# A mixture-of-experts stage with the normalising pass moved behind the next tile's first low part, first weights requested at another point, and one GELU ahead of the loops

**Profile.** How to read it: one execution, slowest core, us unless ns; L and a number is a source line. 1 busy time by engine, 2 the same in 40 slices (tenths; PEclk the granted TensorE clock), 3 DMA queues, 4 the chain that set the end, 5 groups by cost and what they waited for, 6 DMA issues and landing times. The chain is left out here.

```text
span 1295.0 us, 18219 instructions
## 1 busy us (share of the span) xinstructions
PE 1094.1 (84%) x5797; PEld 864.5 (67%) x5798; DVE 619.4 (48%) x1376; ACT 462.6 (36%) x866; POOL 134.6 (10%) x149
## 2 busy tenths in 40 slices
PE   1888964799989899880699999979999999995699
PEld 1334734688978788770577888867878878783474
DVE  8776646556656475554632222322433434247325
ACT  3975412355436354530223333331121212112543
POOL 3000001222232222226000000000000000001000
PEclk9899986899999899995799999989999999997999
DMA  3000073756668685734301424641322303003031
GB/s 110 1 2 1 1 268 112 269 185 241 239 231 330 231 315 209 254 118 138 131 1 65 163 96 164 227 139 66 98 105 65 138 32 105 1 1 134 7 133 58
DMA packets 79379, 167.81 MB, mean 130 GB/s; under 512 B 5808, under 2 KB 22624, under 8 KB 78816
## 3 DMA queue, kind: packets, MB, share of 16 engines
q1 hardware_dynamic: 72368, 149.58, 32.5%
q0 software_dynamic: 3360, 11.01, 2.7%
q10 hardware_dynamic: 3600, 6.56, 1.3%
HBM read 137.50 MB, written 29.62 MB: 129 GB/s over the span
## 5 line engine op out<-in xcount | busy, mean ns | idle before, releaser
L970 PE MATMUL ps_h<-rowsT,w_sb 128*128 128x128 f32 x1536 | 184.4, 283 | 15.8 <-DMA w_sb<-in_L_ffn_w 14.8
L970 PEld LDWEIGHTS ps_h<-rowsT,w_sb 128*128 128x128 f32 x1536 | 183.4, 200 | 19.6 <-issue 17.9
L102 PE MATMUL ps_y<-w_hl,hT_hl 128*128 128x512 f32 x576 | 142.2, 403 | 15.9 <-DVE hT_hl L1052 15.7
L102 PEld LDWEIGHTS ps_y<-w_hl,hT_hl 128*128 128x128 f32 x576 | 107.5, 190 | 44.5 <-DVE hT_hl L1052 20.2
L1117 PE MATMUL ps_a<-hw,countT 128*128 128x512 f32 x512 | 123.0, 392 | 6.2 <-DVE hw L1602 6.2
L1117 PEld LDWEIGHTS ps_a<-hw,countT 128*128 128x128 f32 x512 | 95.8, 188 | 28.5 <-issue 6.0
L102 PE MATMUL ps<-meanT,w_hl 128*128 128x512 f32 x384 | 94.3, 395 | 4.6 <-DVE w_hl L1426 4.6
L102 PE MATMUL ps<-xnT,w_hl 128*128 128x512 f32 x384 | 92.3, 389 | 0.0
L1575 ACT ACTIVATE z<-z,gate 128x512 f32<-128x512 f32 x32 | 23.2, 725 | 190.5 <-DVE z L1611 190.5
L102 PEld LDWEIGHTS ps<-meanT,w_hl 128*128 128x128 f32 x384 | 73.4, 192 | 20.4 <-DVE w_hl L1426 5.0
L1013 ACT ACTIVATE hT<-ps_h,b1T 128x128 f32<-128x128 f32 x192 | 54.7, 368 | 88.4 <-PE ps_h L970 88.3
(11 more groups left out here) (310 smaller groups left out, 1633.2 us busy)
## 6 DMA issues: line engine op xcount, KB each, us to landing
w_sb<-in_L_ffn_w SPq DMA_DIRECT2D x32, 2048.0 KB, 9.2
hT_dram<-h_hl SPq DMA_DIRECT2D x16, 1024.0 KB, 4.0
w<-in_L_gnn_Wl SPq DMA_DIRECT2D x8, 1024.0 KB, 6.7
w<-in_L_gnn_Wr SPq DMA_DIRECT2D x8, 1024.0 KB, 9.1
hT_first<-hT_dram SPq DMA_DIRECT2D x16, 512.0 KB, 4.4
hT_last<-hT_dram SPq DMA_DIRECT2D x16, 512.0 KB, 4.3
f_sb<-in_L_ffn_f SPq DMA_DIRECT2D x2, 4096.0 KB, 14.0
y_dram<-y_out ACTq DMA_DIRECT2D x25, 256.0 KB, 5.0
```

Of the source, the lines that this page charges most:

```text
L102: ins = pe.matmul(ps, left(a, i), right(b, i), start=start and u == 0, stop=stop and u == len(terms) - 1, **kw)
L970: ins = pe.matmul(ps_h[:, f, :], w1_sb[:, b, c, f * P:(f + 1) * P], rowsT[:, c, :], start=c == 0, stop=c == DC - 1)
```

**Old kernel.**

| | before |
|---|---|
| median of 3 (lowest to highest) | 1299.45 us (1297.45 to 1300.29) |
| the profiled execution's own time | 1296.62 us |
| its span | 1295.0 us |
| experts' loops in the span | about 215 to 579 us |
| TensorE / VectorE / ScalarE busy in 215:579 | 332.5 / 207.9 / 175.4 us of 364 |
| granted TensorE clock in 215:579 | 0.97 |
| DMA in 215:579 | 239 GB/s |

**Task.**

```python
# x: 1024 rows of 512; D, F, E, TOP_K = 512, 1024, 16, 2
scores = xf @ gate_w + gate_b
topk_s, topk_i = jax.lax.top_k(scores, TOP_K)
...
for eid in range(e):
    h = gelu(xf @ w1[eid] + b1[eid], approximate=False)
    y = h @ w2[eid] + b2[eid]
    mu = y.mean(axis=-1, keepdims=True)
    var = ((y - mu) ** 2).mean(axis=-1, keepdims=True)
    y = (y - mu) / jnp.sqrt(var + LN_EPS) * gamma[eid] + beta[eid]
    out = out + comb[:, eid:eid + 1] * y
```

**Change tried.** Three things move. The normalising pass of tile g-1 runs in tile g's iteration, behind the first of its two low parts (before the loops y, mean and rs are cleared, so that the first pass works on zeros, and one more pass follows after the loops); the counts of the semaphores shift to match. The load of w1 no longer waits for the last tile's output but for its first product; b2, gamma and beta are loaded by a function of their own at the old wait. One GELU of one column runs on ScalarE ahead of the loops.

```diff
         def load_w1(sp, e, b):
             sp.dma_start(w1_sb[:, b, :, :], ...).then_inc(w1_in[b], 16)
+
+        def load_affine(sp, e, b):
             for i, v in enumerate((b2, gamma, beta)):
                 sp.dma_start(affine[:, b, i, :], ...).then_inc(affine_in[b], 16)
...
                             sp.wait_ge(w2_ready, (e + 2) * W2Q)
                             load_w2(sp, e + 2)
 
+                            sp.wait_ge(h_done, (before + tiles) * 2)
+                            load_w1(sp, e + 2, b)
                             sp.wait_ge(y_ready, before + tiles + 1)
-                            load_w1(sp, e + 2, b)
+                            load_affine(sp, e + 2, b)
...
                         pool.wait_ge(affine_in[b], (pair + 1) * 48)
-                        pool.wait_ge(y_normed, g + 1)
+                        pool.wait_ge(y_normed, g + 2)
                         pool.wait_ge(y_stored, (g + 1) * 16)
                         pool.tensor_tensor(y_out[:, :], y_norm[:, :], affine[:, b, 1, :], ALU.mult
                                            ).then_inc(y_scaled, 1)
-                        pool.wait_ge(y_scaled, g + 1)
+                        pool.wait_ge(y_scaled, g + 3)
...
                     act.nop().then_inc(h_taken, 2)
+                    act.activation(hT[:, 0, 0:1], st.ones[:, 0:1], ACT.Gelu)
                     take_rows(0)
...
                     dve.nop().then_inc(y_done, 1)
+                    dve.nop().then_inc(y_scaled, 2)
+
+                    def norm():
+                        return dve.tensor_scalar(y_norm[:, :], y[:, :], mean[:, 0:1], rs[:, 0:1],
+                                                 ALU.subtract, ALU.mult).then_inc(y_normed, 1)
+
+                    step = kit.dve_chain.on(dve)
+                    dve.memset(mean[:, :], 0.0)
+                    dve.memset(rs[:, :], 0.0)
+                    step(dve.memset(y[:, :], 0.0))
...
                                     dve.tensor_tensor(hT_hl[:, 1, half, :], hT[:, half, :],
                                                       hT_hl[:, 0, half, :].bitcast(F32), ALU.subtract
                                                       ).then_inc(hT_ready, 1)
+                                    if i == 0:
+                                        dve.wait_ge(y_scaled, g + 1)
+                                        norm()
...
                                 rsqrt_steps(dve, step, rs[:, 0:1], mean[:, 1:2], LN_EPS, rs[:, 1:2], rs[:, 2:3])
-                                dve.wait_ge(y_ready, g + 1)
-                                dve.tensor_scalar(y_norm[:, :], y[:, :], mean[:, 0:1], rs[:, 0:1],
-                                                  ALU.subtract, ALU.mult).then_inc(y_normed, 1)
-                                dve.wait_ge(y_normed, g + 1)
                                 assert step.n == STEPS
+                    _, n, last = expert(dve, EX // 2 - 1, 1)
+                    dve.wait_ge(y_scaled, last + n + 1)
+                    norm()
```

More of the change, by code:

```diff
@@ L696, in _ @@
                     load_w1(sp, 0, 0)
+                    load_affine(sp, 0, 0)
                     load_w2(sp, 0)
@@ L700, in _ @@
                     load_w1(sp, 1, 1)
+                    load_affine(sp, 1, 1)
                     sp.wait_ge(xn_stored, 16)
```

**After the run.** Run time stayed within half a per cent, down by 0.35%.

The changed kernel takes 1295.74 us in the median of 22 runs (1292.13 to 1301.91) against 1300.41 us for the kernel before on the same chips; the ratio is 0.9965 with a 95% interval of 0.9954 to 0.9976. It is faster by a third of one per cent. The profiled execution took 1293.81 us, its span is 1292.2 us (before 1295.0).

What follows compares the result with a forecast made beforehand. TensorE was taken to bound the experts' loop, 332.5 of 364 us busy, some 38 us to be had at most; 13 (w1) plus 8.5 (low parts), about 22 us, gave 1278 us, range 1268 to 1290.

Steps and rivals of the forecast that it cites:

- 13 from w1: TensorE's four stops for w1 in the experts' loop and slower first products behind them: earlier loads save about 13 us together.
- 8 to 9 from low parts: TensorE's waits for low parts of h, about 11.7 us outside stretches already counted: 8 to 9 us of them go.
- The place where only part could be kept: Two one-tile experts in a row: w1 stays behind w2, tile at 396.85 begins about 395.5, keeping 1.5 of 4.3 us.
- The GELU ahead of the loops: If it drops the table load from even experts' tiles (1.28 us, 13 tiles), GELU starts earlier; counted within low parts.
- The strongest way to the other side: Scaling delays queued row gathers and second low parts, about 1.5 us in each of 24 tiles: 1313 us; slower 0.06.

**Why the gain was a fifth of the forecast.**

The forecast was 1278 us, about 22 us to be had: 13 from w1 and 8 to 9 from low parts. Measured were 1295.74 us against 1300.41.

**The main cause.** The moved normalising pass gave back about seven tenths of what the other two parts of the change won (0.9872 of the kernel before without it, 0.9965 with it), because of an instruction that neither it nor the diff touches: ScalarE's store of the previous tile. It stands ahead of the split of w2 in ScalarE's program and waits for GpSimd's output. Normalising behind the next tile's first low part made this output late, so ScalarE stood idle 35.8 us ahead of 13 of the splits of w2 (by all releasers 42.7 us, and 13.5 before). Behind the split, on VectorE, hang the statistics of y and then the next tile's first low part, and TensorE waited 20.6 us for low parts where it had waited 15.7. With nothing but that store moved behind the split the kernel took 1283.66 us, 0.9864 of the kernel before, with 8.3 us of such waits. With the normalising pass put back into its old place, and the other two parts kept, it took 1284.32 us (0.9872). Against the changed kernel both win 11 to 13 us back, by the medians or by the ratios, and by different edits.

**w1: right.** The forecast said that the load leaves some 14 us earlier where an expert has two tiles, that w1 stays behind w2 where two one-tile experts follow each other, and that the gain is about 13 us. With the early load alone the kernel was 14.8 us faster (ratio 0.9886, interval 0.9854 to 0.9918). The place where only part could be kept was foretold for 395.5 us, from the 14.0 us that 4 MB took elsewhere; the changed kernel's product began at 395.33, after 2.54 us of waiting. That it came so close is partly luck: the forecast kept w2's own request at 381.33, though TensorE now came there earlier, and in the changed kernel the late splits held that request at 381.42. With the early load alone w2 was asked for at 378.87 and the product began at 393.28. By the traces of the changed kernel the waits for w1 fell by 9.7 us and the slowed products behind them by 5.5.

**Low parts: the step that failed.** The forecast put it so: the first low part "now waits neither for the normalising pass nor for GpSimd's scaling", worth 8 to 9 us. The order on VectorE is as said, but what the split of w2 waits for had been left out of the sum: the pass was taken off VectorE's chain and put into ScalarE's, ahead of the split that feeds VectorE again. In its place the trace shows 4.9 us more of waits, and two more second products slowed to about 7.4 us behind such a wait, about 3 us for the two. With the store out of the way the waits for low parts fell by 7.4 us against before, which is near the forecast's size, but for an order of work that the change does not have, and with 5.7 us of new waits for gathered rows.

**The GELU ahead of the loops: no measurable gain.** The 13 table loads are gone, as expected. But ScalarE had been waiting for TensorE just ahead of them: without the loads it waited 174.5 us for TensorE, with them 155.8. And an earlier GELU did not always bring an earlier low part: with the GELU added to the early loads, one high part was there at 371.01 us, VectorE began the low part only at 372.12, and TensorE waited 0.29 us for it, as against 0.30 in the same tile with the table load. With the early w1 loads in place, adding this GELU changed the time from 1285.24 to 1284.32 us, within the uncertainty.

**The strongest way to the other side** was named as scaling that holds back row gathers and the second low part. Of this only the second low part was seen, and small: TensorE waited 0.3 to 0.5 us for it in four tiles. The late output did its harm through ScalarE's store. In the changed kernel no gather inside the loops was waited for; they came late in the kernel with the store moved behind the split, where TensorE's weight loads waited 5.7 us for them, three times.

**Two small costs** were not in the sum. After the last tile the pass now comes behind two loads of values from a table, and VectorE stood idle 1.73 us ahead of it; from the end of the last second product to the first gather of the next stage it is 14.0 us where it was 12.4. And the first product of the loops took 10.35 us in this trace against 8.78 before; this one is not the change's, since it came out at 8.75 us with nothing but the store moved and at 10.33 with normalising in its old place.

**Is moving the pass worth anything with the store cured?** Not that these runs can show: 1283.66 us with the pass moved and the store behind the split, 1284.32 with the pass in its old place and the store in its old place. The traces say where it goes: 8.6 us fewer waits for low parts, against late gathers and the longer tail. The matching kernel, with the pass in its old place and the store behind the split, was not run, though by their times three waits of the kernel before, 6.95 us together, are of the same kind; so what the pass is worth by itself stays open. Moving the gathers ahead of the scaling was not tried.

**What to carry to other kernels.**

When a step is moved to a later point, follow its result to every engine that waits for it, and look at what stands behind that wait in that engine's program. Here a store waited for late data, and the split of w2 behind it, which does not need these data, started 4.35 us after ScalarE's last work in one tile, and late in 13. In the profile such a wait can appear as idle time with the releaser "issue" (35.8 us here) or be put down to a transfer that the work behind it also needs (6.95 us in the kernel before, in three waits that ended 1.15 to 1.17 us behind a store). Compare these rows before and after, and look whether a store stands just ahead. Removing instructions from an engine that idles just ahead of them can move the idle time and little else: 13 table loads of 16.7 us in all were worth 0.9 us here, within the uncertainty.

**What the runs showed of the hardware that was not expected.**

The step from the store to the split cost time of its own. In the changed kernel the store leaves at 263.13 and the split starts at 264.28, 1.15 us later; between the two the program has the load of a value, the branch on it and the wait for w2. The other splits of the changed kernel that follow a wait at the store start 1.15 to 1.19 us behind it as well, which a wait for w2 would not explain. In the kernel before, at 262 to 264 us, the step was as long, 262.83 to 263.98:

```profile
262.83 0.35 ACTq L992 DMA_DIRECT2D y_dram<-y_out  x1
263.12 0.58 ACT L988 ACTIVATE rowsT<-ps_x 128x512 f32<-128x512 f32 x1
...
263.98 3.91 ACT L998 ACTIVATE w_hl<-w_sb 128x1024 fp32r<-128x1024 f32 x4 [0.28 <-issue]
```

There the copy of rows ran until 263.70, and 0.28 us of the step showed as idle time. So the step costs little where ScalarE still has work to do beside it, and its whole length behind a wait.

VectorE's low part and GpSimd's scaling hold each other up where they meet. The changed kernel, 292 to 306 us:

```profile
303.25 1.31 POOL L933 TENSOR_TENSOR y_out<-y_norm,affine 128x512 f32<-128x512 f32 x1 [9.47 <-DVE y_norm L1053]
303.33 1.78 DVE L1069 TENSOR_TENSOR hT_hl<-hT,hT_hl 128x512 fp32r<-128x512 f32 x1 [0.31 <-ACT hT_hl L1025]
304.64 1.63 POOL L936 TENSOR_TENSOR y_out<-y_out,affine 128x512 f32<-128x512 f32 x1
```

The low part, which takes 0.69 us alone, took 1.78: it ended 0.55 us after GpSimd's multiply (304.56), and GpSimd's add, which takes 1.27 us alone, took 1.63 beside it. The Trainium skill, page "SBUF — State Buffer", section "Who interferes with whom", states that a VectorE instruction with two inputs in SBUF contends with a GpSimd instruction that reads SBUF, the one issued first holding the shared ports; this trace agrees, with the 1.78 us above.

Second products slow down behind a wait too, not only first ones. Two stretches of the changed kernel, each about one second product, the first behind a wait of 2.33 us and the second behind one of 1.04 (the stretch, its length, busy times of TensorE, its weight loads, VectorE, ScalarE and GpSimd with their numbers of instructions, then the granted clock, DMA share and rate in GB/s):

```profile
480.70:488.20 7.50, 7.44 (x26) 5.94 (x27) 1.07 (x3) 0.00 (x0) 3.98 (x4) 0.77 1.03 404
464.90:470.70 5.80, 5.72 (x25) 4.63 (x26) 1.17 (x3) 1.69 (x3) 3.19 (x3) 1.00 1.02 396
```

The granted clock is 0.77 in the first, which lies between the two levels of 1.2 and 2.4 GHz, and 1.00 in the second, the full 2.4 GHz, for 7.4 and 5.9 us of the same work. Not every wait of about 2.3 us had this after it: the one at 275.02 was followed by a product of 5.86 us.
